# A fused FFN, GRU and mixture-of-experts kernel: other order at its start, direct router logits at its end

### What is the reference?

```python
# x: 16 x 128 x 128 (batch, time, channel)
def L0_cond(x, u, v, b, W, fc_bias):       # low-rank conditioned layer, then exact GELU
    z1 = einsum('bfi,bir->bfr', x, v[:, 0]) / 128
    z = einsum('bfr,bor->bfo', z1, u[:, 0]) / 16
    return gelu(einsum('bfi,oi->bfo', x, W) + fc_bias + z + b)
def L0_ffn(x, W1, b1, W2, b2):             # both weights made -1, 0, 1 by mean(|W|)
    return relu(x @ quantize(W1).T + b1) @ quantize(W2).T + b2
def step(H, xs):                           # GRU over the 128 times
    Z = sigmoid(xz + H @ Whz.T + bhz)
    R = sigmoid(xr + H @ Whr.T + bhr)
    H_tilda = tanh(xh + R * H @ Whh.T + bhh)
    H_new = Z * H + (1.0 - Z) * H_tilda
    return H_new, H_new @ Whq.T + bhq
def L1_ffn(y):                             # 32 experts of 32 units; each token takes one
    routed_idx = argmax(y @ router_w.T + router_b)
    return relu(relu(y @ w1[e] + b1[e]) @ w2[e] + b2[e])   # e = routed_idx of the token
x = x + L0_ffn(L0_cond(x, ...))
x = x + L1_ffn(GRU(x, h0=cond_1024))
```

### What was edited?

Start: all large inputs are issued from one queue (SyncE); the gate biases come as two rows twice instead of a 128-row array, and ScalarE makes their float16 copy and that of the first layer's bias rows. 33 warm-up products stand ahead of the first input instead of 24, 4 instead of 6 and 10 later. The two products with the initial state stand ahead of the GELU, the four first hidden products run from banks of their own, and VectorE makes the ternary weights half by half. Four subtractions of GpSimd's bias and router chains go to VectorE in chunk 0's steps.

End: for the last two chunks' tokens the router is multiplied by Whq once (`route`), and logits come from the states in float32, with the biases added by two further products. The last chunk's first half has its hidden products in steps 12 to 15 and half of its output products in steps 14 and 15; its low parts are made one block at a time.

```diff
-LAST_HIDDEN_AT = [5 + c for c in range(8)]
+LAST_HIDDEN_AT = [4 + c for c in range(8)]
-WARM_UP, WARM_LATER, WARM_LAST = 24, 6, 10
+WARM_UP, WARM_LATER = 33, 4
...
         def _(sp):
             sp.dma_start(ffn_sb[:, 0, :], ffn[:, 0, :]).then_inc(ffn1_in, 16)
+            sp.dma_start(first_sb[:], first).then_inc(first_in, 16)
             sp.dma_start(second_sb[:], second).then_inc(second_in, 16)
-            sp.dma_start(gb_sb[:], gate_bias).then_inc(gb_in, 16)
+            sp.dma_start(ffn_sb[:, 1, :], ffn[:, 1, :]).then_inc(ffn2_in, 16)
+            sp.dma_start(gru_sb[:, 0:GATES, :], gru[:, 0:GATES, :]).then_inc(gru_h_in, 16)
             sp.dma_start(xs_sb[:, N:3 * N], xsT[:, N:3 * N]).then_inc(xs_next_in, 16)
             sp.dma_start(gru_sb[:, GATES:7, :], gru[:, GATES:7, :]).then_inc(gru_x_in, 16)
+            sp.dma_start(const_sb[:], consts).then_inc(const_in, 16)
...
         def _(act):
-            act.dma_start(first_sb[:], first).then_inc(first_in, 16)
-            act.dma_start(ffn_sb[:, 1, :], ffn[:, 1, :]).then_inc(ffn2_in, 16)
-            act.dma_start(gru_sb[:, 0:GATES, :], gru[:, 0:GATES, :]).then_inc(gru_h_in, 16)
+            act.dma_start(gb_sb[0:2, :], gate_bias).then_inc(gb_in, 16)
+            act.dma_start(gb_sb[32:34, :], gate_bias).then_inc(gb_in, 16)
...
             low_rank_masked(0, 0)
+            thresholds(0)
             low_rank_masked(0, 1)
-            thresholds(0)
             dve.wait_ge(thr_made, 2)
             for half in range(2):
                 below_threshold(0, half)
-            for half in range(2):
                 ternary(0, half)
             twice_gelu(0)
...
+            def bias_rest(i):
+                at = slice(B2_ROW, B1_ROW + NE)
+                dve.wait_ge(bias_step, 2 * i + 1)
+                whole = bias_sb[at, :] if i == 0 else bias_res[at, 0, :]
+                nc.vector.tensor_tensor(bias_res[at, i, :], whole, b2part[at, i, :], ALU.subtract).then_inc(bias_step, 1)
...
             def wide_last(t, half):
...
-                if t == 15:
-                    finish(K - 2, half)
+                if t >= 13:
+                    last_low_one(2 * t - 26 + half)
...
+            def make_route():
+                pe.wait_ge(whq_rows_in, 16)
+                mm(L_bank[:, N:N + E], whq_rows_sb[:], router_sb[:, 0, :], start=True, stop=True).then_inc(route_mm, 1)
+
+            def route_bias(out):
+
+                mm(out, ones16[:, 0:128], router_rows[:], start=True, stop=False)
+                mm(out, bhq_all[:], router_sb[:, 0, :], start=False, stop=False)
...
+            def last_route_bias(h):
+                route_bias(last_route_bank[h][:, N:N + E])
+
+            def last_logits(h):
+                mm(last_route_bank[h][:, N:N + E], states(K - 1, h), route[:], start=False,
+                   stop=True).then_inc(last_logit_mm, 1)
...
             low_rank(0, 0)
-            low_rank(0, 1)
             pe.wait_ge(ones_set, 2)
             gamma(0)
+            low_rank(0, 1)
...
-            warm_up(WARM_LATER)
             pe.wait_ge(thr_made, 2)
             gamma(1)
-            warm_up(WARM_LAST)
+            warm_up(WARM_LATER)
+            pe.wait_ge(gru_h_in, 16)
+            h0 = vec[:, V_COND:V_COND + B]
+            for gate in range(2):
+                mm(projection(0, gate)[:, 0:B], gru_sb[:, WHR + gate, :], h0, start=True, stop=False,
+                   skip_group_check=True)
...
             def last_before(t, step):
...
-                if t == 12:
-                    last_turn_masks(0)
-                if 13 <= t:
-                    last_hidden(0, [0, 1, 3][t - 13])
-                    last_offset(0, [0, 1, 3][t - 13])
-                    stream(L_bank[:, 0:N], 2)
+                if t == 14:
+                    pe.wait_ge(exp_lo, 2 * (K - 1) * NE)
+                if t >= 12:
+                    for c in (2 * t - 24, 2 * t - 23):
+                        last_hidden(0, c)
+                        last_offset(0, c)
...
+            last_route_bias(1)
             pe.wait_ge(h_made, K * STEPS + 4)
+            last_logits(1)
             last_whq(1)
-            for c in (6, 7):
-                last_hidden(0, c)
-                last_offset(0, c)
-            last_out(0, 0)
-            last_out(0, 1)
-            last_router_logits(1)
-            for c in range(4):
-                last_hidden(1, c)
-            last_out(0, 2)
-            last_out(0, 3)
+            for c in range(4, 8):
+                last_out(0, c)
+            for c in range(2):
+                last_hidden_high(1, c)
             last_turn_masks(1)
```

More of the change, by code:

```diff
@@ L71, in build @@
 def build(nc, xsT, first, second, ffn, gru, gate_bias, consts, expand, router,
-          w1, w2, biases, outT):
+          w1, w2, whq_rows, biases, outT):
     ctx = ExitStack()
@@ L127, in build @@
         router_rows = sb("router_rows", [128, E], F16)
+        whq_rows_sb = sb("whq_rows_sb", [128, C])
+        route = sb("route", [128, E])
+        bhq_all = sb("bhq_all", [128, 128])
         ident = sb("ident", [128, 128], BF16)
@@ L197, in pre_ps, with turned, route_bank, first_hid_bank @@
             return [O_bank[:, 0:N], R_bank[1][:, 0:N]][n] if n < 2 else R_bank[(n - 1) % 2][:, N:2 * N]
-        maskT_ps = L_bank[:, 320:320 + N // 2].bitcast(BF16)
+        def turned(bank):
+            return bank[:, 320:320 + N // 2].bitcast(BF16)
+        def route_bank(q):
+            return R_bank[0] if q == K - 2 else L_bank
+        last_y_bank = [L_bank, O_bank]
+        last_route_bank = [ZH_bank[0], R_bank[1]]
+        def first_hid_bank(half, j):
+            return F_bank[j % 2] if half == 1 or j < 2 else [ZH_bank[1], R_bank[1]][j - 2]
         last_hid_bank = [R_bank[0], ZH_bank[0], F_bank[0], F_bank[1]]
-        last_out_bank = [R_bank[1], ZH_bank[1]]
+        last_out_ps = [L_bank[:, N:N + 128], ZH_bank[1][:, 0:128]]
         first_in, second_in, xs_next_in, xs_in = (sem(n) for n in ("first_in", "second_in", "xs_next_in", "xs_in"))
@@ L229, in build @@
         turn_mm, masks_made = sem("turn_mm"), sem("masks_made")
+        whq_rows_in, route_mm, route_made, bhq_made = (sem(n) for n in
+            ("whq_rows_in", "route_mm", "route_made", "bhq_made"))
         exp_hid_mm, exp_hi, exp_lo, exp_out_mm, res_made, out_sent = (sem(n) for n in
@@ L302, in _ @@
             t_s(router_hi[:], router_sb[:, 0, :], 0.0, None, ALU.add).then_inc(router_hi_made, 1)
[L303 to L309, removed]
+            t_s(router_rows[:], router_sb[:, 1, :], 0.0, None, ALU.add).then_inc(router_hi_made, 1)
             pool.wait_ge(bias_in, 16)
-            pool.wait_ge(bias_set, 1)
+            pool.wait_ge(router_hi_made, 2)
             at = slice(B2_ROW, B1_ROW + NE)
             t_s(b2part[at, 0, :], bias_sb[at, :], 0.0, None, ALU.add).then_inc(bias_step, 1)
[L314 to L321, removed]
+            for i in (1, 2):
+                pool.wait_ge(bias_step, 2 * i)
+                t_s(b2part[at, i, :], bias_res[at, i - 1, :], 0.0, None, ALU.add).then_inc(bias_step, 1)
             pool.wait_ge(bias_step, 5)
@@ L343, in first_relu @@
                 at = slice(half * 128, half * 128 + 128)
-                nc.scalar.activation(hid_first[:, j, at], F_bank[j % 2][:, at], ACT.Relu,
+                nc.scalar.activation(hid_first[:, j, at], first_hid_bank(half, j)[:, at], ACT.Relu,
                                      bias=vec[:, V_B1 + j:V_B1 + j + 1], scale=0.5).then_inc(first_relu_made, 1)
@@ L423, in _ @@
             nc.scalar.activation(spare[:], asum[:, 0:1], ACT.Erf).then_inc(warm_set, 1)
+            act.wait_ge(gb_in, 32)
+            act.wait_ge(gbias_set, 1)
+            nc.scalar.copy(gbias[0:2, :], gb_sb[0:2, :]).then_inc(gbias_step, 1)
+            nc.scalar.copy(gbias[32:34, :], gb_sb[32:34, :]).then_inc(gbias_step, 1)
+            act.wait_ge(second_in, 16)
+            nc.scalar.copy(pre_rows[:], pre_bias_sb).then_inc(pre_rows_made, 1)
             act.wait_ge(ffn2_in, 16)
@@ L476, in _ @@
                         g_high(k + 2)
+                    if k == K - 2 and t == 11:
+                        nc.scalar.activation(bhq_all[:], idle[:], ACT.Identity,
+                                             bias=vec[:, V_BHQ:V_BHQ + 1]).then_inc(bhq_made, 1)
                     act.wait_ge(z_made, step + 1)
@@ L502, in _ @@
                         y_high(k - 1)
-                    if experts and t == (4 if last else 5):
+                    if experts and t == (3 if last else 5):
                         turned_masks(k - 1)
-                    if last and t == 8:
+                    if last and t == 9:
                         last_y_high(0)
-                    if last and t == 12:
+                    if last and t == 11:
                         last_turned(0)
@@ L510, in _ @@
                         expert_high(k - 1, hidden_at.index(t))
[L511 to L516, removed]
+                    if last and t >= 12:
```

(163 more changed lines are left out.)

83 lines of the change are left out of this document (44 added, 39 removed).

### What did one profiled run look like?

One profiled execution on the slowest core, in us unless ns is written; L12 is line 12 of the kernel. 1 busy time (PEld: TensorE's weight loads), 2 busy tenths in 40 slices (PEclk: granted clock), 3 DMA queues, 4 the chain that ended last, 5 costly groups with the idle time before them and its releaser, 6 DMA issues.

```text
span 245.4 us, 10677 instructions
## 1 busy us (share of the span) xinstructions
PE 236.4 (96%) x3855; PEld 189.3 (77%) x3855; DVE 217.8 (89%) x1536; ACT 163.5 (67%) x830; POOL 11.1 (5%) x24
## 2 busy tenths in 40 slices
PE   6999999999999999999999999999999999999996
PEld 6979887778778777787878777777877777777775
DVE  5778999999989899999989999999989998889983
ACT  2567777876768666776668665876668665566652
POOL 4840000000000000000000000000000000000000
PEclk9999999999999999999999999999999999999999
DMA  7910000000000000000000000000000000000000
GB/s 237 384 30 5 3 1 3 3 5 3 1 3 24 4 4 0 25 3 4 4 0 25 3 4 4 23 3 3 3 4 25 4 0 3 25 3 4 1 24 24
DMA packets 3270, 5.71 MB, mean 23 GB/s; under 512 B 554, under 2 KB 2018, under 8 KB 3218
## 3 DMA queue, kind: packets, MB, share of 16 engines
q1 hardware_dynamic: 2738, 4.19, 4.9%
q10 hardware_dynamic: 432, 0.74, 0.9%
q0 software_dynamic: 48, 0.10, 0.1%
HBM read 3.98 MB, written 1.05 MB: 20 GB/s over the span
## 4 chain that ended last, share of the span: by engine, by line
PE 85%; DVE 7%; ACT 3%; issue 2%; DMA 2%; DVEq 0%
PE ZH L1120 11%; PE R L1120 8%; PE O L993 6%; PE ZH L1119 6%; PE F L1043 5%; PE O L990 4%; PE O L946 3%; PE F L1165 3%; PE O L947 2%; PE O L948 2%; PE R L1119 2%; DVE parts L896 2%; PE L L1130 2%; PE R L1165 2%; PE L L1015 2%
## 5 line engine op out<-in xcount | busy, mean ns | idle before, releaser
L1120 PE MATMUL R<-m_p,gru_hi 128*128 128x16 f16 x254 | 44.2, 175 | 0.0
L451 ACT ACTIVATE r_early<-O 128x16 f32<-128x16 f32 x127 | 23.3, 183 | 25.9 <-PE O L993 21.7
L483 ACT ACTIVATE ZH<-ZH 128x16 f32<-128x16 f32 x128 | 21.5, 168 | 26.6 <-PE ZH L1120 23.0
L1120 PE MATMUL ZH<-m_p,gru_hi 128*128 128x16 f16 x254 | 36.7, 169 | 0.0
L896 DVE TENSOR_TENSOR_SCAN parts<-factors,terms 128x48 f16<-128x48 f32 x128 | 32.7, 256 | 2.6
L455 ACT ACTIVATE factors<-R 128x16 f32<-128x16 f32 x128 | 24.5, 192 | 11.6
L620 DVE SCALAR_TENSOR_TENSOR hid_lo<-F,hid_hi 128x128 f16<-128x128 f32 x112 | 31.8, 284 | 0.2 <-issue 0.2
L478 ACT ACTIVATE keep<-z_sb 128x16 f32<-128x16 f32 x128 | 28.2, 220 | 2.3
L863 DVE TENSOR_TENSOR terms<-r_early,factors 128x16 f16<-128x16 f32 x128 | 23.9, 187 | 5.7 <-ACT r_early L451 1.9
L1119 PEld LDWEIGHTS ZH<-terms,gru_lo 128*128 128x128 f16 x128 | 12.2, 95 | 19.0 <-ACT z_sb L457 14.8
L910 DVE TENSOR_TENSOR m_p<-keep,ZH 128x16 f16<-128x16 f32 x128 | 21.9, 171 | 5.4 <-ACT ZH L483 0.3
(11 more groups left out here) (269 smaller groups left out, 1021.1 us busy)
## 6 DMA issues: line engine op xcount, KB each, us to landing
w_sb<-w SPq DMA_DIRECT2D x2, 512.0 KB, 6.6
outT<-res SPq DMA_DIRECT2D x7, 128.0 KB, 2.0
xs_sb<-xsT SPq DMA_DIRECT2D x1, 640.0 KB, 8.7
first_sb<-first ACTq DMA_DIRECT2D x1, 279.0 KB, 3.9
ffn_sb<-ffn SPq DMA_DIRECT2D x1, 256.0 KB, 3.7
ffn_sb<-ffn ACTq DMA_DIRECT2D x1, 256.0 KB, 4.8
second_sb<-second SPq DMA_DIRECT2D x1, 256.0 KB, 4.4
xs_sb<-xsT SPq DMA_DIRECT2D x1, 256.0 KB, 6.3
```

The lines of the kernel that those rows point to most:

```text
L451: nc.scalar.activation(r_early[:, p, :], early_r[:, at], ACT.Sigmoid).then_inc(early_made, 1)
L1120: return mm(out, gru_hi[:, WHR + gate, :], part, start=False, stop=low, skip_group_check=True)
```

### What were the times without the change?

| | |
|---|---|
| Time, median of 3 (lowest to highest) | 247.23 us (247.14 to 247.87) |
| Profiled execution: its time, its span | 247.32 us, 245.4 us |
| Busy: TensorE, its weight loads | 236.4 us (96%), 189.3 us (77%) |
| Busy: VectorE, ScalarE, GpSimd | 217.8 us (89%), 163.5 us (67%), 11.1 us (5%) |
| Chain that ended last | TensorE 85%, VectorE 7%, ScalarE 3%, issue 2%, DMA 2% |
| GpSimd's last instruction | ends at 19.2 us |

### Did it help?

New time over old: 0.9945, so faster.

| | before | after |
|---|---|---|
| Median of 20 executions each | 247.63 us | 246.16 us |
| Mean of all 20 executions each | 247.79 us | 248.43 us |
| Ratio after to before, 95% interval | | 0.9945 (0.9925 to 0.9965) |
| Profiled execution: time, span | 247.32 us, 245.4 us | 245.38 us, 243.6 us |
| First product of step 0's input starts | 13.29 us | 11.38 us |

The kernel became faster by 0.55%, which is 1.36 us of 247.63 us (0.87 to 1.86 us by the interval). The ratio leaves out the slow executions, seven of the changed kernel (251.43 to 255.00 us, granted TensorE clock 0.93 to 0.97 of full speed) and one of the kernel before (251.69 us), but counts two of the changed kernel (248.62 and 248.14 us, clock 0.979) without which the gain would be about 1.8 us.

The account below looks back on a forecast made before the run. Ahead of the first step VectorE and TensorE bound the kernel in turn; behind the last state TensorE does. Start about -1.2 us, end 1.2 us less, steps unchanged: 244.8 us, between 243.8 and 246.2 us.

Parts of the forecast that it names:

- Start, TensorE's rate: Ahead of the first input: 33 warm-up passes instead of 24 fill TensorE's 0.92 us gap; some later products run faster.
- Start, size: Ahead of the first step: GELU about 0.7 us earlier, 0.6 us more behind it; sum about -1.2 us.
- Steps, VectorE: In the first chunk, VectorE's added subtractions mostly fall into waits.
- Steps, TensorE: In the 128 steps between start and end, instructions per step stay nearly unchanged, so their pitch stays.
- End: Behind the last state: 26 products fewer on TensorE, about 0.056 us each, 1.45 us, of which 1.2 us was kept.
- The way to slower that I named: VectorE's four moved subtractions (1.2 us), eight single low parts (2.2 us) lengthen steps, input 0.45 us late: 248.7 us; slower 0.04.
- The single low parts: Eight pieces of work on VectorE, 2.2 us if all lengthen steps.

### Why was the prediction right in direction and too large?

I forecast 244.8 us, 2.4 us less than before, in three terms: 1.2 us from the start, 1.2 us from the end, and nothing lost in the steps between. Measured were 1.36 us. The kernel became faster because nine more warm-up products ahead of the first input let TensorE run the start's float32 products at full rate in four of five profiles (1.45 us earlier at the first step, on average of the four). With 24 warm-up products instead of 33 and nothing else changed, the gain was gone (ratio to the kernel before 1.0018, 0.9983 to 1.0052). It gained less than forecast because the steps, which I took as unchanged, gave 0.49 us back in steps 0 to 4 and 0.63 us around the direct logits, and because the full rate, which I expected once the gap was filled, does not always come: in one of the five profiles the first step came 1.74 us later than before.

Below, the lead is how much earlier than in the kernel before VectorE's scan starts, an instruction that every step has once.

- **Start, TensorE's rate: held in four profiles of five, but not by the filled gap.** I said that 33 warm-up products would fill the idle 0.92 us ahead of the first input and make the float32 products behind it faster. In the changed kernel's profile a low-rank half took 0.49 us instead of 0.80 us, the 256-column product 0.61 us instead of 1.20 us. In the three other profiles with 33 products and the full rate the 256-column product took 0.60 to 0.70 us, in the three profiles with 24 it took 1.06 to 1.22 us. But with the four subtractions on GpSimd again TensorE idled 1.11 us ahead of the first product and was fast all the same. And without the fillers around the logits, where the start is the changed kernel's own and TensorE did not idle ahead of the first product, the products took 0.80 and 1.22 us, the granted clock was still 0.50 (1.2 GHz) from 24 to 36 us, and the first step came 1.74 us later than in the kernel before. What decides when the rate rises stays open. With 24 products ahead and 12 later, the other changes kept, the products took 0.80 and 1.22 us, GELU began at 8.89 us instead of 7.54 us, and the gain was gone (ratio 0.998, 0.9952 to 1.0009), in part because the twelve ran at half rate too. The Trainium skill, "TensorE: Matmul & The Clock Gate", Part 1, gives 106.7 ns between products of 128 columns at 1.2 GHz and 55.6 ns at 2.4 GHz; the trace agrees within 7%, with 0.114 us a warm-up product at the start of the kernel before and 0.058 us at 8.91 us.
- **Start, size: too small for the profile shown, near for the mean.** I took 1.2 us (0.7 us up to GELU and 0.6 us behind it, which add up to 1.3 us). In the changed kernel's profile GELU came 1.21 us earlier and the stretch from there to the first layer's output was 0.70 us shorter. The four profiles with the same code ahead of the first step and the full rate show leads of 1.91, 1.07, 1.70 and 1.11 us there, mean 1.45 us. They differ with when the inputs land: the cast of the second one's bias rows begins at 5.38, 6.21, 5.79 and 6.24 us, and the first product at 4.72, 5.56, 4.47 and 4.47 us. I expected the first input within 0.3 us of its time before (4.64 us); once it was 0.92 us late. That the single queue causes this spread was not tried.
- **Steps, VectorE: failed.** I wrote that its added subtractions in the first chunk would mostly fall into waits. The lead shrank by 0.49 us over steps 0 to 4. With the four subtractions on GpSimd again it did not shrink at all (1.07 to 1.10 us). The instructions take 0.18 to 0.29 us each, and two stood directly in front of instructions of the step's own chain.
- **Steps, TensorE: failed, by leaving a term out.** I expected the steps to keep their pitch. I counted the direct logits (router logits taken straight from the states in float32) only among the products saved behind the last state and left out that the chunk before the last gets them too, in float32. In steps 112 and 113 they take 0.68 and 0.62 us of TensorE, where the float16 form took 0.20 us in all. With fillers they cost 0.63 us of lead between steps 111 and 114. Without their bias product it was 0.41 us, without the fillers nearby 0.23 us.
- **End: held behind the last state, but not free in the steps.** I took 1.2 us behind the last state; it was 1.06 us. Taken with what it costs in the steps, the new end is worth 0.5 us: with it undone the lead stayed (1.28 us at step 111, 1.25 us at the last output), with it the lead rose from 1.39 to 1.88 us. From step 116 to step 127 the lead kept its size (0.77 to 0.81 us), but the kernel before has two long steps there (2.0 us each instead of 1.7 us). Against the kernel with the end undone, the changed one lost 0.27 us in these steps.

Together: the mean start of 1.45 us, less 0.49 us in the first steps, plus 0.5 us net from the end, is about 1.45 us, which lies within the interval of 0.87 to 1.86 us. That it comes so near is in part luck: all four starts in that mean are at the full rate, and the measured 1.36 us is a mean over executions whose starts are not on record. The way to slower that I named (VectorE's moved work lengthening steps) did act, but took 0.5 us of the 3.4 us that I gave it. The single low parts lengthened nothing: from the scan of step 124 to that of step 127, the steps in which they stand, it is 5.17 us, and 5.22 us in the kernel before.

### What carries over to other kernels?

Price moved work where it lands: an instruction of 0.29 us on an engine that is 90% busy lengthens a step if it stands in front of that step's chain, and a float32 product of 32 columns can cost more than the eight float16 ones that it replaces. Find the loss by one instruction that every step has, and subtract its start times between two traces; that shows in which steps a gain is given back, even where the totals agree with a forecast for other reasons. Warm-up products ahead of the first real one can pay, but do not count on them from one profile: check TensorE's rate in several, by the duration of a known product rather than by its busy share.

### What did the runs show of the hardware?

A cast on VectorE was held by a GpSimd subtraction. In timelines of two kernels with the same start:

```profile
4.35 0.90 POOL L311 TENSOR_TENSOR gbias<-gb_sb,gbias 2x384 f16<-2x384 f32 x1 [1.56 <-ACT gbias L433]
4.41 0.88 DVE L725 CAST select<-first_sb 128x16 f16<-128x16 f32 x1 [0.25 <-DMA first_sb<-first]
```

```profile
4.17 0.90 POOL L311 TENSOR_TENSOR gbias<-gb_sb,gbias 2x384 f16<-2x384 f32 x1 [1.38 <-ACT gbias L441]
...
5.54 0.18 DVE L733 CAST select<-first_sb 128x16 f16<-128x16 f32 x1 [1.39 <-DMA first_sb<-first]
```

The first fence is of the kernel without the bias product, the second of the one with the subtractions on GpSimd again. The cast takes 0.18 us when it comes behind the subtraction, and 0.88 us when it comes into it, ending 0.04 us behind it; in the changed kernel it took 0.70 us. The Trainium skill, "SBUF — State Buffer", section "SBUF: two separate sides", says that GpSimd and certain VectorE instructions take a shared port pair in turns, each for a whole instruction; the trace agrees, down to the end times. In the changed kernel's profile this stands at the head of VectorE's chain to GELU.

TensorE's rate can stay low or fall while it is busy throughout. In the profile without the seven fillers around the direct logits its granted clock was 0.50 from 24 to 36 us, although it was busy all of these 12 us. Later in the same profile the clock went from 1.00 to 0.50, from 218 us on, behind 2 us in which TensorE was busy 1.93 us, much of it on float32 products. In the changed kernel's profile, with the fillers, it read 1.00 there; whether the fillers are the reason is not shown. In another profile an idle gap of 1.11 us ahead of the first input did not keep the products behind it from running fast (0.49 us a low-rank half). Also, in the first 20 us the granted clock reads 1.00 while warm-up products take 0.114 us; there the durations tell the rate.

VectorE pauses of 0.15 to 0.40 us, which the profile calls "issue", fall into different steps in kernels whose steps are the same there. What causes them was not found; a difference of 0.3 us in one step between two traces need not come from the change.
